# Attention over heads and a ternary FFN on eight cores: operands ordered (head, token), a second bias buffer, a second place for residual rows, sums of |w| moved

**Profile.** The page is one execution under the profiler, slowest core; times in us unless marked ns, Lnnn a source line. Parts: engine busy times, 40 slices in busy tenths (PEclk is TensorE's granted clock), DMA queues, the critical chain, the costliest instruction groups (busy, mean ns, idle before and its releaser), DMA issues.

```text
span 3091.1 us, 38325 instructions; the slowest of 8 cores (3066.7 to 3091.1 us)
## 1 busy us (share of the span) xinstructions
PE 2898.7 (94%) x13574; PEld 1370.0 (44%) x13574; DVE 1612.0 (52%) x1676; ACT 818.2 (26%) x1649; POOL 229.6 (7%) x420
## 2 busy tenths in 40 slices
PE   6999999999999796668999999999999999999994
PEld 3444444444566442223444444444444444444442
DVE  5200211255555564445577765555775577665554
ACT  4344442244333344443333000001431100000003
POOL 2011221100000000000111000000000000000000
PEclk9999999999999998879999999999999999999997
DMA  9478987855612865667899544444666444444443
GB/s 164 117 182 213 285 225 181 182 118 116 108 26 44 179 197 173 185 192 226 272 314 314 175 151 154 150 158 150 212 228 223 154 151 150 152 155 156 151 150 122
DMA packets 176212, 537.32 MB, mean 174 GB/s; under 512 B 78752, under 2 KB 86944, under 8 KB 140192
## 3 DMA queue, kind: packets, MB, share of 16 engines
q1 hardware_dynamic: 116128, 312.57, 32.6%
q0 software_dynamic: 59904, 222.32, 29.5%
HBM read 551.62 MB, written 33.55 MB: 189 GB/s over the span
## 4 chain that ended last, share of the span: by engine, by line
PE 83%; DMA 9%; ACT 3%; DVE 2%; issue 2%; POOL 0%; another core or an unknown queue 0%; SPq 0%; DVEq 0%; ACTq 0%; POOLq 0%
PE pb L992 34%; PE pb L1015 20%; PE pb L878 14%; PE pb L861 7%; DMA xbscr<-xr 4%; PE pb L899 4%; PE pb L943 2%; PE pb L923 2%; DMA xr<-x 2%; DMA vtile<-vscr 1%; ACT yt L455 1%; DVE stat L586 1%; DMA biasb<-bout 1%; DMA xt<-x 1%; ACT gst L463 1%
## 5 line engine op out<-in xcount | busy, mean ns | idle before, releaser
L992 PE MATMUL pb<-t2f,qsl 128*128 128x512 bf16 x5632 | 1244.7, 385 | 95.0 <-DVE qsl L713 50.7
L992 PEld LDWEIGHTS pb<-t2f,qsl 128*128 128x128 bf16 x5632 | 556.2, 99 | 782.5 <-issue 137.5
L713 DVE SCALAR_TENSOR_TENSOR qsl<-fst,hgam,qsl 128x2048 bf16<-128x2048 f32 x264 | 620.8, 2352 | 28.3 <-DVE qsl L711 0.9
L1015 PE MATMUL pb<-qsl,hid 128*128 128x512 bf16 x2816 | 608.4, 379 | 0.3
L711 DVE TENSOR_SCALAR qsl<-fst,hgam 128x2048 bf16<-128x2048 f32 x264 | 339.1, 1284 | 499.1 <-PE pb L1015 254.0
L878 PE MATMUL pb<-t1f,wsl 128*128 128x512 bf16 x2048 | 453.5, 379 | 0.0
L1015 PEld LDWEIGHTS pb<-qsl,hid 128*128 128x128 bf16 x2816 | 275.4, 98 | 333.0 <-issue 1.2
L463 ACT ACTIVATE gst<-gst 128x1024 f32<-128x1024 f32 x264 | 278.9, 1058 | 317.7 <-DMA gst<-w 314.9
L878 PEld LDWEIGHTS pb<-t1f,wsl 128*128 128x128 bf16 x2048 | 202.2, 99 | 240.9
L573 ACT ACTIVATE yf<-pb 128x512 bf16<-128x512 f32 x64 | 38.2, 597 | 1005.0 <-PE pb L1015 1005.0
L861 PE MATMUL pb<-wsl,t1f 128*128 128x512 bf16 x1024 | 226.8, 383 | 0.0
(11 more groups left out here) (61 smaller groups left out, 1276.1 us busy)
## 6 DMA issues: line engine op xcount, KB each, us to landing
fst<-w SPq DMA_DIRECT2D x264, 1024.0 KB, 5.8
gst<-w POOLq DMA_DIRECT2D x264, 512.0 KB, 8.3
wsl<-wqk POOLq DMA_DIRECT2D x48, 512.0 KB, 7.1
xt<-x POOLq DMA_DIRECT2D x16, 512.0 KB, 43.8
wsl<-wv POOLq DMA_DIRECT2D x16, 512.0 KB, 15.2
vscr<-vtok SPq DMA_DIRECT2D x64, 128.0 KB, 5.2
vtile<-vscr SPq DMA_DIRECT2D x16, 512.0 KB, 4.6
xr<-x POOLq DMA_DIRECT2D x16, 512.0 KB, 7.0
```

Of the source, the lines that this page charges most:

```text
L713: nc.vector.scalar_tensor_tensor(qsl[k][:], src[:], hgam[:, 4 + wi:5 + wi], qsl[k][:], ALU.is_lt, ALU.subtract).then_inc(s_q2, 1)
L992: ins = nc.tensor.matmul(pb[fg % 6][:], kcols(qsl[n % 3], k), t2f[c][:, k * C + sub * 512:k * C + sub * 512 + 512], start=(k == 0), stop=( ...
L1015: ins = nc.tensor.matmul(pb[i][:], hid[:, k * C + i * 128:k * C + i * 128 + 128], qsl[n % 3][:, kk * 512:(kk + 1) * 512], start=(k == 0), ...
```

**Timings so far.**

- time, median of 3 runs: 3089.36 us (3088.38 to 3354.95)
- profiled execution, its own time: 3092.62 us
- its span, slowest core (core 5): 3091.1 us (cores 3066.7 to 3091.1)
- TensorE matmul busy: 2898.7 us, 94%
- VectorE, ScalarE busy: 1612.0 us (52%), 818.2 us (26%)
- chain that ended last: TensorE 83%, DMA 9%, ScalarE 3%, VectorE 2%
- matmuls of the FFN's first two matrices (L992), idle before them: 95.0 us
- scores (L923), mix (L943): mean of one matmul of 128 columns: 403 ns, 402 ns
- transposes of the weights (L932): mean of one: 220 ns

**Task.**

```python
def attn(x, W_qkv, W_out, b_out):        # 16 heads of 128, model width 2048
    qkv = (x @ W_qkv).reshape(b, s, 3, 16, 128)
    q, k, v = qkv[:, :, 0], qkv[:, :, 1], qkv[:, :, 2]
    scores = einsum('bshd,bsHd->bshH', q, k) / sqrt(128)   # head by head, within one token
    w = softmax(scores, axis=-1)
    return einsum('bshH,bsHd->bshd', w, v).reshape(b, s, 2048) @ W_out + b_out

def bitlinear(x, w):
    gamma = mean(abs(w))                                   # over the whole matrix
    return x @ clip(round(w / (gamma + 1e-8)), -1, 1).T

def ffn(x, w1, w2, w3):                                    # width 5632
    return bitlinear(sigmoid(bitlinear(x, w1)) * bitlinear(x, w2), w3)

x = x + layernorm(attn(layernorm(x), W_qkv, W_out, b_out))
x = x + layernorm(ffn(layernorm(x), w1, w2, w3))
```

**Modification.**

- The mask, the scores' columns and the softmax weights are ordered (head, token) instead of (token, head), and so are V's rows: scores and mix take contiguous moving operands. V's tile is loaded by eight DMAs in place of one, and the eviction of the mix writes in the order that lets the projection take contiguous stationary operands.
- The mix follows its scores by three steps instead of two.
- Two bias buffers in place of one; the second half's projection goes through its column blocks in the order 3, 0, 1, 2, and two slabs of the output weights are loaded twice.
- The residual rows of the second half have two places (`xr2`, `xr3`) instead of one, and a row takes four FFN slabs instead of three.
- The jobs that sum |w| lie elsewhere: more in the attention steps and beside the first half's rows, fewer beside the second half's rows.

```diff
-for _g in range(160, 192, 2):
+for _g in range(160, 192):
+    if _g % 3 != 0:
+        G_AT[_g] = 1
+for _g in range(192, 224, 2):
+    G_AT[_g] = 1
+for _g in range(229, 253, 3):
     G_AT[_g] = 1
-for _n in range(26):
-    N_AT[_n] = 2 - _n % 2
-for _n in range(31, 44):
-    N_AT[_n] = 1 + _n % 2
-for _n in range(44, 82):
-    N_AT[_n] = 2 - _n % 2
+for _n in range(0, 27, 2):
+    N_AT[_n] = 1
+for _n in range(40, 83):
+    N_AT[_n] = 1 if _n % 3 == 0 else 2
...
 def g_slot(j):
     if j < J_K0:
         return j % 6
-    if j < J_F:
+    if j < J_O:
         return j % 2
     if j < J_A:
-        return 6 + (j - J_F) % 3
+        return 7
     return 9 + (j - J_A) % 3
...
-          AT("xr2", [128, D], BF16, W0 + 4096 * 5)]
+          AT("xr2", [128, D], BF16, W0 + 4096 * 4), AT("xr3", [128, D], BF16, W0 + 4096 * 5)]
...
-    biasb = AT("biasb", [128, 512], F32, S0 + 4096)
+    biasb = [AT("biasb0", [128, 512], F32, S0 + 4096), AT("biasb1", [128, 512], F32, K0 + 28672)]
...
+        def xr_place(n):
+            return (n % 2, n // 2) if n < 8 else (2 + n % 2, n // 2 - 4)
...
             def v_load(t):
                 if t >= 2:
                     sp.wait_ge(s_mx, 4 * t - 4)
-                sp.dma_start(out=v2[t % 2][:].rearrange("p (g d) -> p g d", g=16),
-                             in_=vscr[t * 128:(t + 1) * 128, :].rearrange("(g t) (h d) -> t h g d", t=8, d=128),
-                             ).then_inc(d_v2[t % 2], 16)
+                src = vscr[t * 128:(t + 1) * 128, :].rearrange("(g t) (h d) -> t h g d", t=8, d=128)
+                for r in range(8):
+                    sp.dma_start(out=v2[t % 2][r:128:8, :].rearrange("p (g d) -> p g d", g=16),
+                                 in_=src[r]).then_inc(d_v2[t % 2], 16)
...
-            for g in range(G_O0):
+            for g in range(G_O1):
+                if g == G_O0:
+                    pool.wait_ge(s_gab, J_O)
+                    for i in range(2):
+                        pool.dma_start(out=wob[i][:], in_=wo[6 + i, :, :]).then_inc(d_wo[0], 16)
+                    pool.wait_ge(s_sc, 32)
+                    for i in range(2, 8):
+                        pool.dma_start(out=wob[i][:], in_=wo[6 + i, :, :]).then_inc(d_wo[1 + (i - 2) // 4], 16)
+                    g_load(J_O)
...
-                if m in range(4, 28, 3):
-                    i = (m - 4) // 3
-                    xr_store(8 + i)
-                    if i < 7:
-                        pool.wait_ge(s_ap[LN_R], 9 + i)
-                        pool.wait_ge(d_xs[2], 16 * (i + 1))
-                        xr_load(9 + i)
+                if m in range(5, 37, 4):
+                    xr_store(8 + (m - 5) // 4)
+                if m in range(8, 32, 4):
+                    xr_next(10 + (m - 8) // 4)
...
             def mix_evict(b):
                 c, t = divmod(b, 32)
                 act.wait_ge(s_mx, b + 1)
-                nc.scalar.activation(qg[c][:, t * 512:(t + 1) * 512], pb[6][:], AF.Copy).then_inc(s_at, 1)
+                nc.scalar.activation(
+                    qg[c][:, t // 4 * 2048:t // 4 * 2048 + 2048].rearrange("p (h g t) -> p g h t", h=16, t=8)[
+                        :, t % 4 * 4:t % 4 * 4 + 4, :, :],
+                    pb[6][:].rearrange("p (g h t) -> p g h t", g=4, t=8), AF.Copy).then_inc(s_at, 1)
...
-                if c == 0 and n <= 27:
-                    it, p = divmod(n - 1, 3)
+                if c == 0 and n <= 35:
+                    it, p = divmod(n - 1, 4)
...
                     ins = nc.tensor.matmul(pb[3 + b % 2][:, g4 * 128:(g4 + 1) * 128], kcols(qg[c], gi),
-                                           kcols(kg[c], gi).rearrange("p (h t) -> p t h", t=8), start=True, stop=True)
+                                           kcols(kg[c], gi), start=True, stop=True)
...
                     ins = nc.tensor.matmul(pb[6][:, g4 * 128:(g4 + 1) * 128], kcols(v2[t % 2], b % 4 * 4 + g4),
-                                           kcols(ptb[b % 2], g4).rearrange("p (h t) -> p t h", t=8),
-                                           start=True, stop=True)
+                                           kcols(ptb[b % 2], g4), start=True, stop=True)
...
-    mask = np.where((p % 8)[:, None] == (p // 16)[None, :], 0.0, BIG).astype(bfdt)
+    mask = np.where((p % 8)[:, None] == (p % 8)[None, :], 0.0, BIG).astype(bfdt)
```

More of the change, by code:

```diff
@@ L34 @@
 G_Q, G_K0, G_K1, G_O0, G_O1 = 64, 128, 160, 192, 224
-L_Q, L_K0, L_K1, L_O = 16, 32, 48, 64
+O_ORDER = ((0, 1, 2, 3), (3, 0, 1, 2))
+L_Q, L_K0, L_K1, L_O, L_END = 16, 32, 48, 64, 74
+O_RING = (0, 1, 2, 3, 4, 5, 14, 15, 4, 5)
 def slab_slot(n):
@@ L43, in slab_slot @@
         return (0, 4, 4, 0)[n // 4] + n % 4
-    return (n - L_Q + 4) % 6
+    if n < L_O + 6:
+        return (n - L_Q + 4) % 6
+    return 2 + n % 2
 def slab_count(n):
@@ L61, in slab_last, with out_slab @@
         return G_K1 + 2 * (n - L_K1) + 1
-    return 255
+    return (239, 239, 239, 239, 207, 207, 231, 231, 247, 247)[n - L_O]
+def out_slab(c, w):
+    if w in (4, 5):
+        return L_O + w + (0, 4)[c]
+    return L_O + O_RING.index(w)
 def slab_before(n):
@@ L106 @@
 J_K0 = GG[128][0]
-J_F = GN[0][0]
-J_A = GN[31][0]
-J_W2 = GN[44][0]
+J_O = [j for g in range(192, 195) for j in GG.get(g, [])][0]
+J_A = GN[40][0]
 def g_slot(j):
@@ L157, in build_program @@
     wob = [AT(f"wob{i}", [128, D], BF16, G0 + 4096 * i) for i in range(2)]
-    wob += [AT(f"wob{i + 2}", [128, D], BF16, K0 + 4096 * i) for i in range(8)]
+    wob += [AT(f"wob{i + 2}", [128, D], BF16, K0 + 4096 * i) for i in range(6)]
     v2 = [AT(f"vtile{i}", [128, D], BF16, V0 + 4096 * i) for i in range(2)]
@@ L208, in build_program @@
         pb = [st.enter_context(nc.psum_tensor(f"pb{i}", [128, 512], F32)) for i in range(8)]
-        d_const, d_bias = sem("d_const"), sem("d_bias")
+        d_const, d_bias = sem("d_const"), sems("d_bias", 2)
         d_x, d_w, d_wo = sems("d_x", 16), sems("d_w", 8), sems("d_wo", 3)
@@ L213, in build_program @@
         d_g = sems("d_g", 12)
-        d_xr, d_xs = sems("d_xr", 3), sems("d_xs", 3)
+        d_xr, d_xs = sems("d_xr", 4), sems("d_xs", 4)
         d_t2, d_f = sems("d_t2", 2), sems("d_f", 3)
@@ L262, in bias_load @@
                     sp.wait_ge(s_gp, 1)
-                else:
-                    sp.wait_ge(s_oev, 8 * k)
-                sp.dma_start(out=biasb[:], in_=bout[k % 4:k % 4 + 1, :].to_broadcast([128, 512])).then_inc(d_bias, 16)
+                elif k == 1:
+                    sp.wait_ge(s_sc, 32)
+                else:
+                    sp.wait_ge(s_oev, 8 * (k - 1))
+                nb = O_ORDER[k // 4][k % 4]
+                sp.dma_start(out=biasb[k % 2][:], in_=bout[nb:nb + 1, :].to_broadcast([128, 512])).then_inc(d_bias[k % 2], 16)
             def t2_tile(c, i):
@@ L288, in sync_program @@
             bias_load(0)
-            for k in range(1, 4):
-                v_load(7 + 2 * k)
-                v_load(8 + 2 * k)
+            bias_load(1)
+            for k in range(2, 5):
+                v_load(5 + 2 * k)
+                v_load(6 + 2 * k)
                 bias_load(k)
             v_load(15)
-            bias_load(4)
+            bias_load(5)
             t2_tile(0, 0)
-            bias_load(5)
-            sp.wait_ge(s_mm, 232)
-            ffn_slab(1)
+            bias_load(6)
             t2_tile(0, 1)
             t2_tile(0, 2)
-            bias_load(6)
+            bias_load(7)
             t2_tile(0, 3)
             sp.wait_ge(s_mm, 240)
+            ffn_slab(1)
+            t2_tile(0, 4)
+            t2_tile(0, 5)
+            sp.wait_ge(s_mm, 248)
             ffn_slab(0)
             ffn_slab(2)
-            t2_tile(0, 4)
-            t2_tile(0, 5)
-            bias_load(7)
             t2_tile(0, 6)
@@ L312, in sync_program @@
                 if n == 31:
-                    sp.wait_ge(d_t2[1], 128)
+                    sp.wait_ge(d_t2[1], 16 * 6)
                 ffn_slab(n)
-                if n in range(7, 31, 3):
-                    if n == 7:
+                if n in range(10, 42, 4):
+                    if n == 10:
                         sp.wait_ge(d_t2[0], 128)
-                    t2_tile(1, (n - 7) // 3)
+                    t2_tile(1, (n - 10) // 4)
             for i in range(8):
@@ L334, in w_load @@
                 else:
-                    src = wo[n - L_O, :, :]
+                    src = wo[O_RING[n - L_O], :, :]
                 if slab_before(n) is not None:
@@ L347, in xr_load, with xr_next @@
             def xr_load(n):
-                k = n % 2 if n < 8 else 2
+                k = xr_place(n)[0]
                 pool.dma_start(out=xr[k][:], in_=x_in[n * 128:(n + 1) * 128, :]).then_inc(d_xr[k], 16)
             def xr_store(n):
-                k = n % 2 if n < 8 else 2
+                k = xr_place(n)[0]
                 pool.wait_ge(s_xp, n + 1)
                 pool.dma_start(out=xbscr[n * 128:(n + 1) * 128, :], in_=xr[k][:]).then_inc(d_xs[k], 16)
+            def xr_next(n):
```

(106 more changed lines are left out.)

**Outcome.** The edit saved 4.8% of the run time.

The changed kernel takes 2943.76 us as the median, against 3091.39 us for the kernel before on the same chip: a ratio of 0.952 (95% interval 0.9502 to 0.9539). In some executions the cores of one die run at a lower clock, and those are left out of every comparison here.

What follows compares the result with a forecast made beforehand. TensorE was taken to set the end. From 3089 us, 87 (attention steps), 115 (second half's rows) and 10 (bias buffer) were taken off and 15 (half-way step) added: 2892 us, predicted as 2890, range 2850 to 2945.

Steps and rivals of the forecast that it cites:

- A step falls from 5.51 to 4.15 us: 64 attention steps: contiguous moving operands cut four scores or mix matmuls from 0.92 to about 0.24 us, saving 87 us.
- The 122 us lost beside the second half's rows: First FFN slabs: TensorE idling and lowered clock blamed on one residual buffer's add, store, load, add; two places save 115 us.
- About 15 us are lost at the half-way step: Half-way step: first \|w\| slab queues behind six output-weight slabs, ScalarE waits for it in order; about 15 us lost.
- The second bias buffer takes perhaps 10 us off the first half's rows: First half's rows: of 25 us lost, the buffer takes perhaps 10, since the store-and-load chain stays.
- The rival: Attention steps: moved \|w\| sums make ScalarE wait 228 us in all, giving about 3120 us; no separate chance given.

**Why the prediction was right on the sum and wrong on part of the causes.**

The change made the kernel 147.6 us faster, 3091.39 to 2943.76 us. **The main cause is that the residual rows of the second half no longer hold up the FFN beside them: that stretch went from 731.4 to 609.2 us. Four weight slabs a row instead of three and fewer sums of |w| beside the rows bring it together; the second residual place adds nothing to these two.** The order (head, token), which gives the attention steps contiguous moving operands, brought about 80 us more, and some 55 us of all this were given back, since sums of |w| now stand in ScalarE's queue in front of work that TensorE waits for. The forecast was 2890 us, 2850 to 2945.

- *A step falls from 5.51 to 4.15 us, 87 us in all, and TensorE keeps the lead.* Right: 4.12 us in the trace, and with the old order put back the kernel took 3023.86 us, 80 us more. The Trainium skill (page "SBUF — State Buffer", section "Door 1: The DMA port swizzle") says that SBUF is read in lines of 16 bytes and that every access that goes to a new line pays. The old moving operand stepped by 8 bf16 elements, 16 bytes, and the trace agrees: 0.90 to 0.92 us for four matmuls of 128 columns, against 0.22 contiguous.
- *The 122 us lost beside the second half's rows follow the one residual buffer; with two places the loss should go nearly whole, 115 us.* The size was right, 122.1 us, and the cause was wrong, so that the size came out is in part luck. With one place put back and all else as changed, the kernel took 2938.27 and 2942.6 us, the same as with two. The forecast took the 40 us that a row needed, 15 of them the store, as fixed by the place, and had no term for how a late row reaches TensorE.

  The waits show the path: in SyncE's queue a row's transposition stands in front of the next weight slabs, and before, SyncE waited 257.4 us there, VectorE 101.1 us for slabs, and TensorE 50.7 us for VectorE; another 42.9 us it waited for ScalarE, whose FFN work stands behind the rows' layernorm. After, SyncE's wait is 38.3 us, and VectorE waits for no slab.

  Two changes did it. One is the time that a row may take: three slabs are 20.8 us of TensorE work, four are 27.7. With one place, four slabs alone took the stretch from 731.4 to 663.8 us. The other is the sums: fewer of them alone took it to 685.3 us, and both changes to 609.3, where TensorE idles 1.3 us.

  How the sums lengthen a row is read from the traces and not tested by itself: their loads stand in the DMA queue in front of a row's store, and with 39 of them in two buffers and four slabs a row ScalarE waited 6 to 8 us a row for such a load. The median store landed 15.1 us after its issue before, and 7.3 us with 14 sums, four slabs and one place; but a load of |w| stands right in front of most stores in both, and what differs too is that before three weight slabs were issued at the same moment. The second place helps while 39 sums stand there in two buffers: 647.0 against 663.8 us with four slabs.
- *About 15 us are lost at the half-way step, where the first sum of |w| is queued behind output-weight slabs.* The mechanism was right and the size too small: the load landed 31.11 us after its issue, the mix waited 29 us for ScalarE, and the matmuls behind it began at the lower of the two clock levels (eight in 3.41 us instead of 1.73). Of the 88 us that the shorter steps save, 60.5 were left in that stretch, which had also taken over 3.5 us of matmuls from the next, so some 24 were lost. The forecast's picture of the chain had left this place out: before the change TensorE already idled 6.7 us there for a load of V.
- *The second bias buffer takes perhaps 10 us off the first half's rows.* Wrong: that stretch grew from 131.2 to 160.1 us, though it had 3.5 us of matmuls less. The bias loads did leave the chain, but the forecast didn't price the eight sums of |w| that were put beside these rows, one for each, with one buffer. ScalarE stood behind their loads six times, 8.72 to 15.42 us. With these eight and the sums of the first ten steps after the half-way step moved elsewhere, the rows took 117.8 us, the steps ended 17 us sooner, and the kernel took 2881.39 us. Without these sums the forecast's gain there would have been about right (131.2 to 117.8 us, 3.5 of it the matmuls that moved), but that it is the bias buffer's isn't shown: no run leaves that buffer out alone.
- *The rival: sums in the attention steps make ScalarE wait some 6 us at each of 38 places, which gives about 3120 us.* It did not come in that form. In the steps ScalarE waited for such a load three times, 35.5 us in all, 31.2 of them at the half-way step.

So two terms were missed, by 9 us at the half-way step and by 42 us beside the first half's rows; 7 us came back beside the second half's rows. With some small differences (the profiled executions lie 152.1 us apart, the medians 147.6) this is why the time came out 54 us above the forecast, 1.2 us inside the upper end of the range.

**What to carry to other kernels.**

Before a wait is put down to a buffer, ask what else makes each link of its chain long, and through which queue it reaches the engine that sets the time. Here the rows held TensorE up because the next weight slabs stood behind a row's transposition in one queue, and fewer sums and more time for each turn did what the second buffer was meant to do. Filler work on an engine that takes its work in order isn't free because the engine is half idle: if its load can be late, everything behind it is late too, so put it where nobody waits for that engine. Moving 13 such sums was worth 62 us here (2943.76 to 2881.39 us).

**What the runs showed of the hardware.**

- A stride cost on the moving side and not on the stationary side: just after the attention steps, 40 projection matmuls took 8.65 us in the chain both with the stationary operand read in steps of 16 elements (before) and contiguous (after), though the mean weight load fell from 145 to about 100 ns; here it is hidden behind matmuls of 512 columns.
- The time of a 512 KB store depends on what moves with it, in its own queue and in the other. With one place, three slabs a row and 14 sums, each store but the last stands right behind one load of |w|; over all eight cores the median landed after 12.5 us where three 1 MB weight slabs were under way beside it, and after 5.7 us where none was. In the kernel before, of the stores with three slabs beside them, the median was 11.3 us behind one load of |w| and 14.4 us behind two.
